# Moving the turned maxima to another slot of TensorE's list, and splitting the wait for a listing's arrays

### What is the reference?

```python
# first layer, feed-forward: each token goes through its 4 best of 16 experts
logits = jnp.einsum('bsh,eh->bse', x, router_w) + expert_bias
scores = jax.nn.softmax(logits, axis=-1)
top_w, top_idx = jax.lax.top_k(scores, TOP_K)
...
# second layer, attention: 32 heads of 8 numbers
scores = jnp.einsum('bihd,bjhd->bhij', q, k) * scale
scores = scores + (c[:, :, None, :] - c[:, None, :, :]).transpose(0, 3, 1, 2)
scores = jnp.where(causal[None, None], scores, -jnp.inf)
p = jax.nn.softmax(scores, axis=-1)
o = jnp.einsum('bhij,bjhd->bihd', p, v).reshape(b, s, D)
return o @ Wo.T
```

### What does the change do?

The turned maxima move from slot 8 of the list to the end of slot 7, which puts them ahead of the values of slot 7. The eight pieces that shared slots 9 to 11 in threes and a two now stand in twos in slots 8 to 11. The order of pieces and maxima among themselves, by which VectorE goes, stays the same. In the listing the seven loads go to two semaphores: four (`again`, `later`, `steps`, `count`) to `tables`, with `again` first, and three (`nth`, `order`, `empty`) to `lists`. The scan on VectorE and TensorE's first product wait for the first four; VectorE's first list and ScalarE wait for the other three.

```diff
-LATER = (..., (0, 1), (2, 3), (TURN,), (4, 5, 6), (7, 8, 9), (10, 11))
+LATER = (..., (0, 1), (2, 3, TURN), (4, 5), (6, 7), (8, 9), (10, 11))
...
         @block.sync
         def _(sp):
-            for sb, name in ((later, "later"), (again, "again"), (steps, "steps"), (count, "count"), (nth, "nth"),
-                             (order, "order"), (empty, "empty")):
+            for sb, name in ((again, "again"), (later, "later"), (steps, "steps"), (count, "count")):
                 sp.dma_start(sb[:], a[name]).then_inc(tables, 16)
+            for sb, name in ((nth, "nth"), (order, "order"), (empty, "empty")):
+                sp.dma_start(sb[:], a[name]).then_inc(lists, 16)
             tails(sp)
...
         @block.tensor
         def _(pe):
-            pe.wait_ge(tables, 16 * 7)
+            pe.wait_ge(tables, 16 * 4)
...
             nc.scalar.activation(ex[:], lm[:], ACT.Exp).then_inc(ex_ready, 1)
+            act.wait_ge(lists, 16 * 3)
             for g in range(groups):
...
             link(nc.vector.tensor_scalar(by_tile(self_[:]), rep[:], 0.0, None, ALU.is_lt))
-            dve.wait_ge(tables, 16 * 7)
+            dve.wait_ge(tables, 16 * 4)
             link(nc.vector.tensor_tensor_scan(upto[:].rearrange("p e t -> p (e t)"), again[:].rearrange("p e t -> p (e t)"),
...
                 if g == 0:
-                    dve.wait_ge(tables, 16 * 7)
+                    dve.wait_ge(lists, 16 * 3)
```

More of the change, by code:

```diff
@@ L350 @@
 LATER = ((12, 13), (14, 15), (16, 17), (18, 19), (20, 21), (22, 23),
-         (0, 1), (2, 3), (TURN,), (4, 5, 6), (7, 8, 9), (10, 11))
+         (0, 1), (2, 3, TURN), (4, 5), (6, 7), (8, 9), (10, 11))
 def row_entries(units):
@@ L1017, in experts @@
         at, pos, cnt = ht[:, 0], dn[:, 0], dn[:, 1]
-        listing = ("tables", "chain", "ex_ready", "ones_set", "ranked", "marked",
+        listing = ("tables", "lists", "chain", "ex_ready", "ones_set", "ranked", "marked",
                  "tall_ready", "nth_ready", "listed", "indexed", "which_ready")
-        (tables, chain, ex_ready, ones_set, ranked, marked, tall_ready, nth_ready,
+        (tables, lists, chain, ex_ready, ones_set, ranked, marked, tall_ready, nth_ready,
          listed, indexed, which_ready) = (c.sem(n) for n in listing)
```

### Where does the old version spend its time?

The page is one execution under the profiler, slowest core; times in us unless marked ns, Lnnn a source line. Parts: engine busy times, 40 slices in busy tenths (PEclk is TensorE's granted clock), DMA queues, the critical chain, the costliest instruction groups (busy, mean ns, idle before and its releaser), DMA issues. The chain is left out here.

```text
span 1439.5 us, 26684 instructions
## 1 busy us (share of the span) xinstructions
PE 1103.2 (77%) x7861; PEld 515.5 (36%) x7861; DVE 1127.7 (78%) x3622; ACT 897.5 (62%) x1703; POOL 463.1 (32%) x683
## 2 busy tenths in 40 slices
PE   5466766666516999990687899899989888678995
PEld 2122222222313666660462333232333323343664
DVE  7999999999877444445857999999999997476664
ACT  4899999999722443332572666666666677265452
POOL 1333333333104777772120222222222222123331
PEclk9555555555556999995796999999999999798998
DMA  4477786776454222227244111111111110400001
GB/s 129 108 140 144 147 156 135 147 143 122 91 175 123 74 78 78 78 81 232 72 151 153 45 58 55 65 55 60 54 59 57 55 62 29 110 1 1 1 15 44
DMA packets 222661, 128.94 MB, mean 90 GB/s; under 512 B 164680, under 2 KB 202696, under 8 KB 222136
## 3 DMA queue, kind: packets, MB, share of 16 engines
q1 hardware_dynamic: 201096, 100.96, 28.3%
q0 software_dynamic: 6896, 16.04, 3.4%
q10 hardware_dynamic: 14528, 10.24, 2.8%
HBM read 55.60 MB, written 37.62 MB: 65 GB/s over the span
## 5 line engine op out<-in xcount | busy, mean ns | idle before, releaser
L1809 ACT ACTIVATE qkv_made<-qkv_lower 128x1024 f32<-128x1024 f32 (+3 forms) x256 | 208.0, 871 | 105.7 <-PE qkv_lower L1625 105.7
L454 PE MATMUL a_sc<-l_k,l_q 16*128 16x512 bf16 (+3 forms) x384 | 164.1, 499 | 115.9 <-DVE a_mx L645 113.2
L1589 PE MATMUL qkv_upper<-l_k,all_y 64*128 64x512 bf16 (+3 forms) x768 | 211.8, 338 | 44.6 <-DVE qkv_mx L2003 25.2
L1999 DVE CUSTOM_DVE_ANT_0 all_y<-qkv_upper,all_mask 128x384 bf16<-128x384 f32 (+3 forms) x512 | 231.5, 485 | 9.2 <-PE qkv_upper L1589 3.0
L1855 POOL TENSOR_SCALAR_AFFINE_SELECT qkv_made<-qkv_made 128x256 f32<-128x256 f32 x256 | 103.0, 408 | 364.1 <-ACT qkv_made L1809 274.4
L645 DVE CUSTOM_DVE_ANT_0 a_rows<-a_sc,all_mask 128x1024 bf16<-128x1024 f32 (+7 forms) x256 | 191.5, 748 | 1.2 <-PE a_sc L454 1.2
L1625 PE MATMUL qkv_lower<-all_y,l_k 64*128 64x384 bf16 (+3 forms) x768 | 173.4, 330 | 6.7 <-DVE all_y L2020 0.9
L2003 DVE TENSOR_REDUCE qkv_mx<-qkv_upper 128x1 f32<-128x512 f32 x256 | 172.9, 686 | 6.9 <-PE qkv_upper L1589 6.6
L1644 PE MATMUL qkv_upper<-qkv_made,qkv_v_heads 128*32 128x384 f32 (+3 forms) x1920 | 177.5, 433 | 0.0
L518 ACT ACTIVATE a_unread<-a_rows 128x1024 bf16<-128x1024 bf16 (+7 forms) x256 | 170.6, 667 | 0.0
L509 ACT ACTIVATE a_rows<-a_rows 128x1792 bf16<-128x1792 bf16 (+6 forms) x112 | 117.0, 1045 | 15.3 <-DVE a_rows L655 15.3
(11 more groups left out here) (260 smaller groups left out, 1975.2 us busy)
## 6 DMA issues: line engine op xcount, KB each, us to landing
qkv_made<-out_rows SPq DMA_DIRECT2D x16, 512.0 KB, 8.1
o_rows<-qkv_made SPq DMA_DIRECT2D x32, 256.0 KB, 2.0
l_k<-k_rows SPq DMA_DIRECT2D x60, 128.0 KB
all_y<-q_rows SPq DMA_DIRECT2D x128, 48.0 KB
a_raw<-in_gate ACTq DMA_DIRECT2D x16, 224.0 KB, 2.9
a_raw<-in_up ACTq DMA_DIRECT2D x16, 224.0 KB, 3.5
ride_wd<-in_down SPq DMA_DIRECT2D x1, 3584.0 KB, 16.8
k_rows<-qkv_parts SPq DMA_DIRECT2D x8, 384.0 KB, 3.3
```

The costliest lines, as they stand in the source:

```text
L454: last = nc.tensor.matmul(sc[:, n % 3, lo // 512, 0:w], q_sb[32 * h:32 * h + hd, u % 2, qb * P:(qb + 1) * P], k_sb[32 * h:32 * h + hd, u % ...
L1589: nc.tensor.matmul(row[:, n % SLOTS, 0:w], q_sb[of_head, u % RING, POS[qb] * P:(POS[qb] + 1) * P], k_sb[of_head, u % RING, lo:lo + w], sta ...
L1809: nc.scalar.activation(probs[:, n % GR, lo:hi], st[:, n % 2, lo:hi], ACT.Exp).then_inc(exp_done, 1)
L1999: nc.vector.tensor_tensor_reduce(out=passed[:, n % SLOTS, 0:w], in0=tile[:, 0:w], in1=mask[:, at:at + w], scale=1.0, scalar=-3e38, op0=ALU ...
```

### How fast was the old version?

| what | before |
|---|---|
| time, median of three runs | 1442.72 us |
| profiled execution, its span | 1439.5 us |
| busy over the span: PE, DVE, ACT, POOL | 77%, 78%, 62%, 32% |
| second attention, 880 to 920 us: PE, DVE, ACT busy | 36.09, 36.69, 27.08 of 40.00 us |
| granted TensorE clock there, share of full | 1.00 |
| listing: the array `count`, from issue to landing | 2.0 us |
| listing: the array `order`, 1280 KB, from issue to landing | 5.4 us |

### What was predicted before the run?

VectorE was taken to set the pace in the second attention, and the listing to be one chain. 1442.7 - 14 (attention) - 2.4 (listing) = 1426.3 us; the prediction was 1426.5 us, 8 times in 10 between 1420.5 and 1438.

### What happened to the run time?

Change in run time: -0.24%.

The changed kernel takes 1439.53 us (median of six runs, 1436.56 to 1440.94), the kernel before 1442.97 us in the same series. The ratio is 0.9976, with a 95% interval of 0.9965 to 0.9988: faster by 3.4 us, where 16 us were forecast.

What follows compares the result with a forecast made beforehand.

Steps and rivals of the forecast that it cites:

- turn the maxima ahead of its multiplication with the values in slot 7: Second attention, TensorE: turning starts at about 1006.4, ends before 1007.1, ahead of VectorE's need; the wait totals 19.9 us.
- delay that piece: Second attention: values after the turning put the next piece at about 1008.15, VectorE being through the addition at about 1008.1.
- its terms (0.6 + 0.8): Second attention, TensorE: added to the turning's start at 1006.4, they were to put the next piece at about 1008.15.
- The listing's term: Listing: VectorE's scan no longer stands for the last of seven loads; 2.4 us should come off the end.
- I allow 0.2 us there: Second attention, slot 9: two pieces a slot leave fewer queued ahead of the values, a loss of 0.2 us.
- The addition of the terms: Second attention: about 0.45 us a unit remains as gain, 14 us over 31 units.
- 0.62 us: Second attention: VectorE's wait for TensorE's turning of the maxima, 31 times, 19.9 us in all.
- the strongest way to the other side: Slots 8 and 9: pieces behind the values starve VectorE by 0.8 us or more a unit, about 1446 us; slower: 0.04.

### Why was the prediction wrong?

The direction was right, the size was not: 1426.5 us were forecast, 1439.53 us measured, outside the range of 1420.5 to 1438. Point by point:

- That TensorE could turn the maxima ahead of its multiplication with the values in slot 7 of its list, and that they would then be ready before VectorE asks for them, held: VectorE's wait for them fell from 19.9 us to 0.7 us.
- That these values, now between the turning and the next piece of rows (scores whose maxima VectorE takes), would delay that piece held as well, with another size: 0.05 us at most was forecast, and it came 0.20 us late. The forecast put the piece 1.75 us behind the turning's start, of which its terms (0.6 + 0.8) give only 1.4; the trace has 1.76 us (1004.38 to 1006.14). The 0.20 us were made good at piece 7, which VectorE reads 0.20 us sooner.
- The listing's term held. The forecast was 2.4 us for a scan that no longer waits for the large arrays; the stretch to the first gather became 2.3 us shorter, and a kernel with the listing's part alone took 1440.46 us against 1443.49 us.
- The step that failed is the sentence "Two pieces a slot also leave fewer queued ahead of the values of slot 9; I allow 0.2 us there." The term was three times too small: it cost 0.61 us a unit (two heads of the second attention), 19 us over 31 units. With piece 7 alone put back behind these values, and everything else of the change kept, a unit fell from 14.04 to 13.43 us and the kernel took 1421.17 us. Its reason was off too: not fewer pieces but one more stands ahead of these values, 4 to 7 in place of 4 to 6, and the added one is the one that is held.
- The addition of the terms had a slip beside this: 0.62 us less at most 0.05 and 0.2 leaves 0.37 to 0.42 us a unit, not 0.45, and the sum would have been 1427.3 to 1428.8 us. With 0.61 in the place of 0.2 nothing is left of the 0.62 us, and the unit fell by 0.08 us.

The main cause of the measured outcome is this place of piece 7, in slot 9 of TensorE's list. The pieces of rows and the turned maxima go through a ring of three PSUM slots, so piece 7 can't be written before VectorE has read piece 4. With piece 7 ahead of the values of groups 4 and 5, TensorE stood 0.52 us for that read, and the values and the next unit's first scores stood with it. The prediction counted what VectorE would find in the queue, and not that TensorE, which works through its list in order, has to fill that queue before it may go on. Two things follow from the hold. VectorE has less work left when the values begin (1.03 us; the values, the scores and the next piece take 1.42 us), and waits 0.39 us for piece 8. And the first exponential of the next unit is late, so that further waits of TensorE on ScalarE (0.45 us) and of VectorE on TensorE (0.20 us) come later in the unit. By the distances of VectorE's starts, piece 8 came 0.47 us and piece 16 0.13 us later than before, against 0.70 us by which the addition came sooner. The sum of the waits that the trace counts for VectorE was 27.8 us before and 28.3 us after.

That it is the hold, and not the moved turning or a list that is full, is shown from three sides. Piece 7 back behind the values: 18.4 us faster. The turning moved with the listing's split kept and the pieces left in their threes: 1422.25 us, 18.2 us below the kernel with the split alone. Piece 8 put ahead of the values as well: 21.4 us slower, with TensorE held twice. With ScalarE's copy of the outputs moved behind the second exponential the kernel took 1436.71 us, so the part of the loss that goes through ScalarE there is some 3 to 4 us (2.8 by the times, 4.0 by the traces).

The granted clock of TensorE was 1.00, the level of 2.4 GHz, from 880 to 1180 us in the kernel before, in the changed one and in every experiment; the clock has no part in what the second attention gained or lost there.

The prediction had named the strongest way to the other side with the right place, the pieces behind the values in slots 8 and 9, but as a danger of 0.8 us a unit with a small chance. What happened was 0.61 us of that, by a hold that it did not name.

What stays open: how much of the 3.4 us the attention's part brought. The traces show 2.4 us from the first addition to the last, but in the profiled executions the stage behind the last output copy took 210.6 us in the changed kernel (1228.2 to 1438.8) and 208.2 us before (1231.3 to 1439.5). The granted clock there, a mix of the levels of 1.2 and 2.4 GHz, was 0.88 in the changed kernel and 0.89 before, and TensorE was busy 167.04 and 165.03 us with the same number of products. Of all seven kernels, the two with 0.88 took 210.6 and 211.0 us for this stage and the five with 0.89 took 208.1 to 208.3 us, so the longer end goes with the clock; why it was lower in these two executions is not shown. Also open is a fourth slot in the ring, which wasn't tried: the code gives all of its two PSUM tiles of four times 512 numbers to scores, pieces and outputs. The Trainium skill, in "PSUM — Partial Sum Buffer", section "PSUM: the matmul accumulator", has the memory as 8 banks of 2 KiB in a partition, which these two tiles fill; no run here shows that bound.

### What carries over to other kernels?

When an engine works through one list in order and feeds a ring, ask of each entry which earlier read it has to wait for, and what stands behind it in the list: an entry that waits for a ring slot holds back all the work behind it, even work that was ready. A long block that needs no ring slot belongs behind the entry that just fills the ring without a wait, so that the reader has the most to do while the block runs. A wait that a trace shows can be removed in full and still give almost nothing; sum all waits of the engine that sets the pace, before and after, rather than the one that was aimed at.

### What did the runs show that was not expected?

- One 64x256 piece, 0.28 us of TensorE, in one place or the next of TensorE's list, was worth 18.4 us of 1440. Busy time does not point at the place: from 880 to 1180 us VectorE was busy 277.46 of 300 us in the changed kernel and 288.19 us with piece 7 put back.
- The profile puts no idle time on VectorE's wait for piece 4 in the changed kernel, yet the starts of the addition and of the piece stand 0.81 us apart, 0.61 us before. In the kernel before it likewise shows none for piece 7, which starts 0.55 us behind piece 6 there and 0.34 us in the changed kernel. Waits of this size are found by the distance of starts rather than by the brackets.
